# One PSUM bank for both transposes around the first layer's scans, with another order on TensorE and ScalarE

**Profile.** The page is one execution under the profiler, slowest core; times in us unless marked ns, Lnnn a source line. Parts: engine busy times, 40 slices in busy tenths (PEclk is TensorE's granted clock), DMA queues, the critical chain, the costliest instruction groups (busy, mean ns, idle before and its releaser), DMA issues. The chain is left out here.

```text
span 2086.3 us, 22996 instructions
## 1 busy us (share of the span) xinstructions
PE 1476.2 (71%) x6835; PEld 1145.9 (55%) x6835; DVE 1571.2 (75%) x2457; ACT 903.3 (43%) x1176; POOL 1361.2 (65%) x1404
## 2 busy tenths in 40 slices
PE   2777777778654666666763189999967429999990
PEld 1555555556453554554552167777745218887780
DVE  7777767777664898899996767777758557999992
ACT  1333333333216676776763035555537313444430
POOL 5777777777637777767772377777730417777774
PEclk9766666666667777777776589999975559999995
DMA  5322223222214455555554134444455213434332
GB/s 131 103 77 82 81 72 87 72 81 82 72 41 115 153 179 167 170 176 180 171 163 141 51 81 94 90 100 93 91 112 181 94 25 75 106 94 104 94 95 52
DMA packets 216424, 220.57 MB, mean 106 GB/s; under 512 B 107182, under 2 KB 170115, under 8 KB 216067
## 3 DMA queue, kind: packets, MB, share of 16 engines
q1 hardware_dynamic: 167555, 147.32, 23.9%
q0 software_dynamic: 45024, 58.36, 13.3%
q10 hardware_dynamic: 3744, 13.63, 1.7%
HBM read 117.72 MB, written 101.46 MB: 105 GB/s over the span
## 5 line engine op out<-in xcount | busy, mean ns | idle before, releaser
L607 POOL DMA_INDIRECT gathered<-table,idx x1272 | 1244.1, 978 | 525.6 <-issue 392.9
L1671 DVE COPY_PREDICATED spare<-spare,psum 64x512 f32<-64x512 uint8 x294 | 217.0, 738 | 151.1 <-ACT spare L1291 110.6
L943 PE MATMUL psum<-rounded 128*128 128x512 f32 x1144 | 274.0, 396 | 22.1 <-DVEq L1664 22.1
L943 PEld LDWEIGHTS psum<-rounded 128*128 128x128 f32 x1144 | 213.7, 190 | 66.1 <-DVEq L1664 22.5
L640 POOL DMA_INDIRECT arena<-scan,rowidx x100 | 103.4, 1034 | 157.0 <-DMA scan<-ea 102.0
L1291 ACT ACTIVATE spare<-psum 64x512 f32<-64x512 f32 x82 | 48.4, 591 | 301.0 <-PE psum L943 300.6
L1092 ACT ACTIVATE arena<-psum 128x1024 f32<-128x1024 f32 x52 | 53.3, 1024 | 236.4 <-PE psum L730 143.1
L1683 DVE TENSOR_SCALAR_CACHE_REDUCE rounded<-spare,rowcol 128x1024 fp32r<-128x1024 uint16 x110 | 134.4, 1267 | 0.2
L744 PE MATMUL psum<-ident,arena 128*128 128x128 f32 x416 | 101.7, 391 | 40.2 <-DVE arena L1523 19.8
L1532 DVE TENSOR_TENSOR arena<-gathered,wgt 128x512 f32<-128x512 f32 x52 | 36.2, 696 | 115.9 <-DMA gathered<-table,idx 115.9
L943 PE MATMUL psum<-rounded_keep 128*128 128x512 f32 x456 | 122.4, 418 | 0.0
(11 more groups left out here) (270 smaller groups left out, 3439.3 us busy)
## 6 DMA issues: line engine op xcount, KB each, us to landing
scan<-arena SPq DMA_DIRECT2D x52, 768.0 KB
scan<-ostage SPq DMA_DIRECT2D x130, 256.0 KB, 2.1
gathered<-table,idx POOLq DMA_INDIRECT x1272
d_mlp<-arena ACTq DMA_DIRECT2D x26, 512.0 KB, 2.7
arena<-d_mlp SPq DMA_DIRECT2D x52, 256.0 KB, 4.4
ea<-in_edge_attr SPq DMA_DIRECT2D x104, 128.0 KB
spare<-src_row SPq DMA_DIRECT2D x98, 128.0 KB, 3.7
spare<-src_quarter SPq DMA_DIRECT2D x98, 96.0 KB, 3.0
```

Source lines behind the costliest of these rows:

```text
L607: pool.indirect_dma_start(out=out[:, j, hf, :], out_offset=None, in_=tab[layer], in_offset=bass.IndirectOffsetOnAxis(ap=idx[:, j, hf * NCH ...
L943: last = nc.tensor.matmul(P[:, bank + t, :], parts[layer][n][:, b:b + 2, :].rearrange("p b d -> p (b d)"), tile(layer, m, u)[:, hf * CH:(h ...
L1671: picked = v.copy_predicated(rows[m % 2][halves[hf], :], quarter[m % 2][halves[hf], q - 1, :], P[halves[q % 2], bank + q // 2, :])
```

**Timings so far.**

- median of 3 runs: 2083.64 us (2082.31 to 2084.15)
- the profiled execution's own time: 2088.11 us
- its span, first to last instruction: 2086.3 us
- mean granted TensorE clock: 0.777
- busy TensorE / VectorE / ScalarE / GpSimd: 1476.2 / 1571.2 / 903.3 / 1361.2 us
- window 300 to 350 us: TensorE / VectorE / ScalarE / GpSimd busy: 37.76 / 35.69 / 15.91 / 37.80 us
- granted clock in that window: 0.68

**Reference program.**

```python
h = jnp.maximum(_layernorm(x, axis=-1), 0.0)
# layer 0
msg = h[src] * edge_weight[:, None]
neigh_sum = jax.ops.segment_sum(msg, dst, num_segments=n)
deg = jax.ops.segment_sum(jnp.ones_like(edge_weight), dst, num_segments=n)
h_neigh = neigh_sum / jnp.maximum(deg, 1.0)[:, None]
x = x + h @ W_self.T + b_self + (h_neigh @ W_neigh.T + b_neigh)
```

```python
d = gelu(layer_norm(edge_attr_3 @ Wd1 + bd1, g1, b1))
d = gelu(layer_norm(d @ Wd2 + bd2, g2, b2))
```

**Patch.** The transpose out writes bank 5 too, and not bank 6. The transpose in waits for the evacuation of the chunk before, where it waited for that chunk's scan, and the transpose out no longer waits for an evacuation. On TensorE the transposes stand at other places of the loop body: out of the last iteration's slot 1, the MLP's first products, in of slot 0; later out of slot 0, the MLP's second products, in of slot 1. ScalarE evacuates the last iteration's slot 1 before the squares of layer 0, and slot 0 before those of layer 1. VectorE's, GpSimd's and SyncE's programs are the same.

```diff
             def l0_in(i, k):
                 pe.wait_ge(S("L0 msg made", k), past(i + 1))
-                pe.wait_ge(S("scanned", 1 - k), n_scanned(0, i + k))
+                pe.wait_ge(S("evacuated", 1 - k), n_evacuated(0, i + k))
                 for j in range(J):
                     last = nc.tensor.transpose(P[:, 5, j::J], msg[k][:, j * 128:(j + 1) * 128], ident[:, :])
                 last.then_inc(S("in transposed", k), 1)
 
             def l0_out(i, k):
                 pe.wait_ge(S("scanned", k), n_scanned(0, i + 1))
-                pe.wait_ge(S("evacuated", 1 - k), n_evacuated(0, i + k))
                 for j in range(J):
-                    last = nc.tensor.transpose(P[:, 6, j * 128:(j + 1) * 128], scanb[k][:, j::J], ident[:, :])
+                    last = nc.tensor.transpose(P[:, 5, j * 128:(j + 1) * 128], scanb[k][:, j::J], ident[:, :])
                 last.then_inc(S("out transposed", k), 1)
...
                 norm_transpose(0, 0)
-                l0_in(i, 0)
+                if not first:
+                    l0_out(i - 1, 1)
                 if more:
                     mlp1_products(i + 1)
+                l0_in(i, 0)
                 pe.wait_ge(S("gelu made"), past(g + 1))
                 norm_transpose(0, 1)
-                if not first:
-                    l0_out(i - 1, 1)
                 pe.wait_ge(S("gelu made"), past(g + 2))
                 if not first:
                     pe.wait_ge(S("norms2 made"), past(i))
                     norm_transpose(1, 0)
-                l0_in(i, 1)
+                l0_out(i, 0)
                 if not first:
                     pe.wait_ge(S("gelu made"), past(g + 3))
                     norm_transpose(1, 1)
                 if more:
                     mlp2_products()
+                l0_in(i, 1)
                 l0_hist(i)
-                l0_out(i, 0)
...
                 gelu1(0, g + 1)
+                if not first:
+                    evacuate(0, i - 1, 1, 5)
                 if more:
                     squares(0, i + 1)
                 gelu1(1, g + 2)
                 if not first:
-                    evacuate(0, i - 1, 1, 6)
                     second_gelus(n, slot, g + 3)
+                evacuate(0, i, 0, 5)
                 if more:
                     squares(1, i)
-                evacuate(0, i, 0, 6)
...
-            evacuate(0, NIT - 1, 1, 6)
+            evacuate(0, NIT - 1, 1, 5)
```

**Forecast.** The prediction took GpSimd's indirect gathers to pace the first layer's steady part, with only the layer's end growing: 2083.64 us before plus 1.8 us for the later last transpose out gives 2085.4 us, range 2082.8 to 2088.6 us.

**After the run.** Change in run time: +0.15%.

| | before | after |
|---|---|---|
| median, 29 runs each | 2085.02 us (2081.56 to 2088.47) | 2087.72 us (2081.03 to 2092.80) |
| ratio after / before | | 1.0015, 95% interval [1.0008, 1.0021] |
| the profiled execution's own time | 2088.11 us | 2081.44 us |
| its span | 2086.3 us | 2079.6 us |
| mean granted TensorE clock | 0.777 | 0.783 |

In microseconds the ratio is +3.1 us, with an interval of 1.7 to 4.4 us (2085.02 times 0.0015, 0.0008 and 0.0021); the two medians differ by 2.7 us. The change made the kernel slower by a little: by about 0.15%, and by 0.21% at the far end of the interval. One thing must be known before the two profiles are laid side by side: the profiled execution after is one of the quickest of its 29, 6.3 us under their median, and the one before lies 3.1 us over its own. The two spans differ by 6.7 us the wrong way round, so spans say nothing here.

A forecast was written before the change was run, and what follows sets the result against it.

The forecast's parts named there:

- The period of the loop stays: First layer's steady loop: both transposes in come later, but the delays fit in VectorE's waits, 3.19 us before the second product.
- The route to a slower kernel: First layer's loop: the scans' longer round outgrows the gather wait, 0.3 us in each of 26 iterations, about 2093 us; chance 0.15.
- Everything behind the last scan stands on the path: End of first layer: prefix products, row indices and the gather of last rows wait behind the last transpose out, 1.8 us later.
- The sum: End of first layer: last scan at about 559.7 instead of 556.48 us, last transpose out near 561.2 instead of 559.44 us.

**Why the prediction was right.**

The forecast was 2085.4 us, within 0.2% of before, with a range of 2082.8 to 2088.6 us. Measured were 2087.72 us and a ratio of 1.0015 [1.0008, 1.0021], which is within 0.2%, with the interval's end just beyond it. Of the 2.3 us between forecast and measurement, 1.4 us are the starting point: the three runs before had a median of 2083.64 us, the 29 runs had 2085.02 us. As a difference, 1.8 us were forecast and 3.1 us measured, with an interval of 1.7 to 4.4 us.

- **The main cause, stated outright.** With one bank for both transposes, the last transpose in of the first layer waits until the evacuation of the chunk before is over, and that evacuation stands behind two gelus. There is no later gather for it to hide behind. From the start of the last gather to the last transpose in, the kernel before takes 3.15 us and the changed one 6.29 us. About half of these 3.1 us is absorbed, because the kernel before held its last transpose out back for an evacuation anyway: it started 7.27 us behind the last gather, and now starts at 8.75 us. 1.51 us remains in front of the gather of last rows: GpSimd's idle time there is 12.69 us in place of 11.18 us, and 13.10 us in a second profile. With the old last iteration put back and the other 25 in the new form, it was 11.24 us. With only the last iteration new it was 12.22 us, at a granted clock of 1.00 where it had been 0.50.
- **It is the wait, not the order.** With the new order and two banks, the idle time was 10.02 us. Compared by the start of the last transpose out, which the clock did not touch, the shared bank costs 2.29 us and the new order gives back 0.81 us of them, together 1.48 us. A further 0.36 us by which that kernel's idle time is shorter came with a higher granted clock, 1.00 in place of 0.50. The wait can't simply be left out. Both transposes write the same 512 columns of the bank, so the transpose in would overwrite a chunk that ScalarE has yet to read. Here even a guard by address would ask for it. The Trainium skill, in "PSUM — Partial Sum Buffer", section "PSUM bank collisions raise a hardware error", asks for more, namely that PSUM be guarded by semaphores per bank and quadrant and not by address; no run here tests that.
- **"The period of the loop stays" was right.** The transposes in do come later, and VectorE waits for them: 32.4 us between 200 and 600 us, where it was 1.2 us. It waits that much less for gathered rows, 54.9 us in place of 85.3 us, and GpSimd issues gathers with the same 0.3 us between them. Most of this comes from the new order: with two banks the two waits were 30.5 and 54.1 us. Four further transposes of 1.1 us in all in each of 25 iterations, 27.5 us of work, left the ratio at 1.0006 [0.9992, 1.0020]. The route to a slower kernel, 0.3 us more in each iteration, is not what happened.
- **"Everything behind the last scan stands on the path" was right.** 96 transposes put in front of the last transpose in lengthened the idle time by 11.42 us and the median by 11.62 us, on the same chip. With 32 of them the idle time was 8.25 us over the kernel before and the time only 5.8 us, interval 3.5 to 8.1; what became of the rest was not found.
- **The sum.** The last transpose out was to start 1.8 us later; counted from the last gather it starts 1.48 us later (8.75 less 7.27 us). The last scan was to start 3.2 us later and starts 3.10 us later. The mechanism and the size of the terms hold. What the forecast did not say is that the path leaves the last gather: in the changed kernel the last transpose in started 6.55 and 6.54 us behind VectorE's last product of the MLP's norms in two profiles, and 6.29 and 6.69 us behind the last gather.
- **What stays open.** The whole kernel measured +3.1 us, interval 1.7 to 4.4. GpSimd's idle time at the end of the layer accounts for 1.5 to 1.9 us of it. The whole way from the last gather to layer 1's first gather was 77.93 us before, and 80.25 and 79.58 us in two profiles of the changed kernel, 1.7 to 2.3 us more; but its part behind the first gather of last rows took 65.80 us before, 66.62 and 65.54 us after, so it shows no steady loss of its own. The pauses between the loop's gathers stay at 0.3 us in every profile. In a second comparison on one chip the changed kernel was even with the one before, 1.0000 [0.9989, 1.0012]. What is beyond some 2 us may be no more than the width of the measurement; no run located it.
- **Occupancy would hardly have told.** The Trainium skill, in "Perfetto Trace Analysis", section "Identifying the Most-Contended Engine", takes the engine with the highest occupancy as the one to look at, and warns that matmul busy time is no good measure for TensorE. In the loop before, TensorE and GpSimd were busy for 37.76 and 37.80 us of the same 50 us, so the rule names the right engine, by 0.04 us. The warning is borne out in so far as TensorE's busy time did not mean that it paced the loop: work added to it cost nothing. What told the two apart was the waits. GpSimd's were never longer than the 0.3 us between two gathers, while TensorE waited for VectorE's scans for 44.6 us of the 400 us between 200 and 600 us.

**What to carry to other kernels.**

A dependency that grows longer in a loop paced by something else, and still fits in the loop's waits, was paid for once here, in the last iteration, where nothing paces any more: read the loop's waits for the slack, and then the chain from the pacing engine's last instruction to the next stage. A bank saved in PSUM turns "wait for the reader of the input" into "wait for the evacuation of the output"; keep a second bank for the last iteration where the end counts. When a change is worth a tenth of a per cent, compare one idle time that it sets, and count on whole times only to bound it. Read the clock beside it and take more than one profile: the same tail of the changed kernel measured 12.2 us at the higher clock, and 12.69 and 13.10 us at the lower.

**What the runs showed of the hardware that was not expected.**

The issue of a gather on GpSimd takes a slightly different time in different executions, with the same instructions: 946 to 958 ns on average between 50 and 550 us. Over 416 gathers that is up to 5 us, which is what separates the shortest loop (520.36 us) from the longest (524.87 us), and more than the change under study. Part of it is a handful of long issues, of 1.04 to 1.47 us: 3 of 400 in the changed kernel's first profile, 11 of 396 in its second. The others took about 0.94 us in the one and 0.95 us in the other. Most of the difference goes with the chip: four profiles on one chip lie between 946 and 948 ns, and two on another at 957 and 958 ns. In the same comparisons the median of the kernel before was 2082.97 us on the first chip and 2089.82 us on the second.

The clock granted to TensorE moved a tail of a few microseconds by itself. In the last iteration of the changed kernel it stood at 0.50 (1.2 GHz), and a group of four transposes took 1.09 us. In the kernel where only the last iteration was new, the same group met a clock of 1.00 (2.4 GHz) and took 0.63 us. In both, three groups of four transposes had run one behind the other and the same pause of 2.04 us had followed. What TensorE did in those last microseconds does not tell the two apart, and why the clocks differed is open. With 96 transposes in a row the clock was 0.50 for the first microseconds and 1.00 after 566 us, and 76 of them took 8.00 us, 0.105 us each. A difference of half a microsecond in such a tail may be the clock's and not the edit's.
